# Gathers eight groups ahead instead of three, and edge chunks of half the size, in a two-layer graph network on one core

## The chip, the cores and the metric

The kernel runs on one core of a Trainium2 chip. The metric is device time in microseconds. The engines are PE (TensorE: matmuls, with its weight loads shown as PEld), DVE (VectorE), ACT (ScalarE), POOL (GpSimd) and SP (SyncE, which here only issues transfers). They run their own instruction streams and wait for one another with semaphores.

## The reference, cut to what matters

Two layers of message passing over a graph of 12500 nodes with 412500 edges, sorted by destination. Layer 0 sends a small network over every edge and averages at the destination; layer 1 sums softmax-weighted rows at the destination.

```python
h = relu(layernorm(x))                                   # layer 0
m = relu(concat([h[src], edge_attr]) @ W_msg.T + b)      # 128 + 64 inputs per edge
m = relu(m @ W_msg2.T + b2)
h_neigh = segment_sum(m, dst) / maximum(count, 1)
x = x + concat([h, h_neigh]) @ W_apply.T + b_apply
h = relu(layernorm(x))                                   # layer 1
alpha = softmax of edge_weight within each dst
agg = unit(segment_sum(alpha * h[src], dst))
x = x + layernorm(unit(0.5 * (h @ W_self + agg @ W_nb + biases))) * gamma + beta
```

## The kernel before

Edges are padded to 3224 tiles of 128 and worked on in 806 groups of G = 4 tiles; eight groups make a body, and the bodies are written out one after another. Since the first product is linear, h @ W_n is computed once for every node beforehand and stored as `p_table` in DRAM; the edges then only need its rows.

Per group of layer 0 the work is:

- POOL gathers the rows of the group's 512 source nodes with four indirect transfers (`gather`, L493), 128 rows of 512 bytes each, into `rows_ring`. This ring has eight slots of four tiles, one slot for each k of a body. The source numbers stand in `idx`, two buffers, each for 16 groups.
- PE transposes the four tiles into one of the two banks `ps_m1t` (L1124) and adds the product of the group's 512 edge rows with `we_sb` on top (L1127). The latter's end increments `m1t_in_psum`, which frees the ring's slot.
- ACT takes the relu of it into `m1t_sb` (L581). PE multiplies with `w2` (bias L1062, products L1065), ACT takes the relu again (L587), and PE multiplies by a one-hot matrix (L1065 again), which sums by destination. DVE makes the one-hot matrices (L889) and adds the sums into `acc` (L886). PE handles the second product two groups behind the first and the sums four groups behind.
- SP loads the edge rows, transposed, in chunks into `ef_ring` (`edges0`, L374): two slots, each with 2048 edges (four groups), one on the lower and one on the upper 64 partitions.

Beside this, in layer 0, DVE computes the softmax of the edge weights in scans between bodies, and the last bodies carry the start of the next layer.

Layer 1 gathers rows of `h_table` in the same way; PE multiplies them by weighted one-hot matrices into one of four banks (L1180) and increments `sums1_in_psum`; DVE adds two tiles at once.

In `gather`, `used` is `m1t_in_psum` in layer 0 and `sums1_in_psum` in layer 1. Before the gathers of group n, POOL waits until `used` has reached n + 1 - NEAR, with NEAR = 3. `load_idx` on SP waits for the same counters. For a chunk of edges SP waits until the groups that used its slot are through:

```python
if chunk >= 2:
    sp.wait_ge(S["m1t_in_psum"], 4 * chunk - 4)
```

`later(i)` is true when i is at least 1. `pool_turns` is a semaphore that no engine waits for; before, POOL increments it in the loop that zeroes `acc` between the layers (L507).

Of the kernel before, what the change touches and what calls it, by code (L numbers as in the profile page):

```python
# [31 lines left out]
E = 412500  # L32
DE = 64
G = 4
T = -(-E // (P * G)) * G
EP = T * P
NG = T // G
# [14 lines left out]
LN_EPS = 1e-5  # L52
NORM_EPS = 1e-9
FILLS = -(-T // 512)
NEAR = 3
WS = ["wn", "wa1", "w2", "wa2", "wself", "wnb"]
BS = ["b_msg", "b2", "b_apply", "b_self", "b_nb", "gamma", "beta"]

# [1 line left out]
def gnn(nc, x, edge_t, src_ring, dst_halo, dst_tiles, tile_base, weight_flat, mats, we, rows, out):  # L60
# [6 lines left out]
    with ExitStack() as ctx:  # L67
        def sb(name, shape, dt=F32):
            return ctx.enter_context(nc.sbuf_tensor(name, shape, dt))

        def sem(name):
            return ctx.enter_context(nc.semaphore(name))
# [4 lines left out]
        work = sb("work", [P, (10 * G + T // P + 1) * P])  # L77
# [7 lines left out]
        we_sb = sb("we_sb", [2 * DE, P])  # L85
# [63 lines left out]
        wgt = work[:, 10 * 512:10 * 512 + LEN]  # L149

        m1t_sb, m2_sb = place[6:8], place[8:10]
        ef_ring = [work[DE * n:DE * n + DE, 0:2048] for n in range(2)]

        ring4 = [rows_ring[:, 4 * n:4 * n + 4, :] for n in range(6)]
        normed0, ht0, p_out = ring4[0:2], [flat(r) for r in ring4[2:4]], [flat(r) for r in ring4[4:6]]
# [10 lines left out]
        ps_z, ps_m1t, ps_m2, ps_agg = banks[0:2], banks[2:4], banks[4:6], banks[6:8]  # L166
# [17 lines left out]
            squares_ready norms_in_psum norm_root_ready nb_in_psum u_ready  # L184
            scalar_order unit_arg_ready unit_root_ready var2_ready root2_ready scale2_ready rows2_ready scaled_ready fin_ready""".split()
        S = {n: sem(n) for n in names}
        pair_names = "ht_stored p_stored h2_stored h2_loaded self_stored edges_loaded idx0_loaded idx1_loaded"
        S2 = {n: [sem(f"{n}_{h}") for h in range(2)] for n in pair_names.split()}
        S2 |= {n: [sem(f"{n}_{h}") for h in range(4)] for n in ("self_loaded", "out_stored")}
        s_x = [sem(f"x_loaded_{n}") for n in range(-(-NBATCH // 3))]  # L190
        s_rows = [[sem(f"rows{layer}_gathered_{k}") for k in range(8)] for layer in range(2)]
        s_idx = [S2["idx0_loaded"], S2["idx1_loaded"]]
# [4 lines left out]
        def later(c, lag=1):  # L197

            return not isinstance(c, int) or c >= lag
# [57 lines left out]
        def live(i, k, lag):  # L257

            return not isinstance(i, int) or 0 <= 8 * i + k - lag < NG
# [46 lines left out]
        def _(sp):  # L306
# [61 lines left out]
                    sp.dma_start(xq[0:NREST, NTF, :], x[NTF * P:N, :]).then_inc(S["x_reloaded"], 16)  # L368

            def edges0(i, beside=None):  # L370
                for chunk in range(2 * i, min(2 * i + 2, -(-NG // 4))):
                    if chunk >= 2:
                        sp.wait_ge(S["m1t_in_psum"], 4 * chunk - 4)
                    sp.dma_start(ef_ring[chunk % 2], edge_t[chunk, :, :]).then_inc(S2["edges_loaded"][chunk % 2], 16)  # L374
                if i >= 2 and i % 2 == 0 and i // 2 + 1 < NPAIR:
                    sp.wait_ge(S["m1t_in_psum"], 8 * i)
                    load_idx(0, i // 2 + 1)
                if beside is not None:
                    load_pre(beside)
# [85 lines left out]
        @block.gpsimd  # L465
        def _(pool):
            pool.memset(xq[:, NTF:NT, :], 0.0).then_inc(S["pad_zeroed"], 1)
            pool.memset(ident[:, :], 0.0).then_inc(S["pool_order"], 1)
            pool.iota(iota[:, :], [[1, 2 * P]], base=0, channel_multiplier=0,
                      allow_small_or_imprecise_dtypes=True).then_inc(S["constants_made"], 1)  # L470
            pool.memset(ones_b[:, :], 1.0).then_inc(S["constants_made"], 1)
            pool.memset(onec[:, :], 1.0).then_inc(S["constants_made"], 1)
            pool.memset(eps[:, :], LN_EPS).then_inc(S["constants_made"], 1)
            pool.memset(unit_eps[:, :], 2.0 * NORM_EPS).then_inc(S["constants_made"], 1)
            pool.memset(zeroc[:, :], 0.0).then_inc(S["constants_made"], 1)
            pool.wait_ge(S["pool_order"], 1)
            pool.affine_select(out=ident[:, :], in_=ident[:, :], compare_op=ALU.not_equal, fill=1.0,
                               base=0, pattern=[[-1, P]], channel_multiplier=1).then_inc(S["constants_made"], 1)

            def gather(layer, table, i):  # L480
                used = (S["m1t_in_psum"], S["sums1_in_psum"])[layer]
                pair = i // 2
                turn = (pair + layer) % 2
                if i % 2 == 0:
                    pool.wait_ge(s_idx[layer][turn], 16 * (pair // 2) + 16)
                for h in range(2):
                    for k in range(4):
                        if 8 * i + 4 * h + k >= NEAR:
                            pool.wait_ge(used, 8 * i + 4 * h + k + 1 - NEAR)
                        if not live(i, 4 * h + k, 0):  # L490
                            break
                        for j in range(G):
                            pool.indirect_dma_start(  # L493
                                out=rows_ring[:, 16 * h + G * k + j, :], out_offset=None, in_=table[:, :],
                                in_offset=bass.IndirectOffsetOnAxis(ap=idx[:, turn, 32 * (i % 2) + 16 * h + G * k + j:32 * (i % 2) + 16 * h + G * k + j + 1], axis=0),
                            ).then_inc(s_rows[layer][4 * h + k], 16)

            pool.wait_ge(S["bias_ready"], 1)
            for h in range(2):
                pool.wait_ge(S2["p_stored"][h], 16 * used(2, h))  # L500
                pool.wait_ge(S2["ht_stored"][h], 16 * used(2, h))
            for i in range(NBODY + 1):
                gather(0, p_table, i)

            with pool.Fori(0, NBATCH) as c:
                pool.wait_ge(S["x1_in_psum"], c + 1)
                pool.sem_inc(S["pool_turns"], 1)  # L507
                pool.tensor_copy(acc[:, batch(c)], zeroc[:, :].to_broadcast([P, G * P])).then_inc(S["sums_zeroed1"], 1)
            for h in range(2):
                pool.wait_ge(S2["h2_stored"][h], 16 * used(2, h))  # L510
            for i in range(NBODY + 1):
                gather(1, h_table, i)
# [540 lines left out]
        def _(pe):  # L1053
# [62 lines left out]
            def layer0(i):  # L1116
                for k in range(8):
                    if live(i, k, 0):
                        g, slot = 8 * i + k, k % 2
                        pe.wait_ge(s_rows[0][k], 64 * i + 64)  # L1120
                        if later(g, 2):
                            pe.wait_ge(S["m1t_ready"], g - 1)
                        for j in range(G):
                            pe.matmul(tiles(ps_m1t[slot])[j], rows_ring[:, G * k + j, :], ident[:, :], start=j == 0, stop=False, is_transpose=True)  # L1124
                        chunk, rows_of = k // 4, slice(DE * (k // 4), DE * (k // 4) + DE)
                        pe.wait_ge(S2["edges_loaded"][chunk], 16 * i + 16)
                        pe.matmul(ps_m1t[slot][:, :], we_sb[rows_of, :], ef_ring[chunk][:, k % 4 * 512:k % 4 * 512 + 512], start=False, stop=True).then_inc(S["m1t_in_psum"], 1)  # L1127
                    if live(i, k, 2):
                        g, slot = 8 * i + k - 2, k % 2
                        pe.wait_ge(S["m1t_ready"], g + 1)  # L1130
# [3 lines left out]
                    if live(i, k, 4):  # L1134
                        g, slot = 8 * i + k - 4, k % 2
# [118 lines left out]
```

## Time and profile before

| what | value |
|---|---|
| median of 3 runs | 9613.47 us (9612.92 to 9618.42) |
| profiled execution, own time | 9613.47 us |
| its span, first to last instruction | 9611.7 us |
| PE busy, POOL busy | 6155.9 us, 6169.5 us (64% each) |
| DVE busy, ACT busy | 3553.0 us, 1122.0 us |
| mean granted clock of TensorE | 0.718 |
| gathers | 3224 in each layer, mean 959 and 950 ns |
| edge chunks | 202 transfers of 512 KB |

Layer 0's gathers run from 92.7 to 4907.8 us, those of layer 1 from 4967.7 to 9546.6 us. In a row of instructions, the number in brackets is the idle time of the engine before it, with what ended it; "issue" means that the profile shows nothing it waited for, "remote" that a semaphore's increment ended the wait which the profile can't put down to an instruction. A gather's busy time is that of writing out and starting the transfer, not that of the data.

### The profile page before, as it was taken

The numbers are of one execution on the slowest core, as the hardware profiler recorded it, in microseconds if no ns is written. First come the engines' busy times: TensorE is split into PE (matmuls) and PEld (weight loads), VectorE is DVE, ScalarE is ACT, GpSimd is POOL, SyncE is SP. The second block draws the span as 40 slices with busy tenths as digits, with TensorE's granted clock in tenths as the row PEclk, the third lists the DMA queues.
The fourth block names the chain that finished last, engine by engine and source line by source line (L and its number), as shares of the span: only waits on it lengthen the run. The fifth ranks groups of instructions, "written<-read, shape, count | busy, mean of one in ns | idle before, by whom it ended". The sixth has DMA issues, their size and how long they took to land.

```text
span 9611.7 us, 88594 instructions
## 1 busy us (share of the span) xinstructions
PE 6155.9 (64%) x26549; PEld 4562.7 (47%) x26549; DVE 3553.0 (37%) x12551; ACT 1122.0 (12%) x2108; POOL 6169.5 (64%) x6486
## 2 busy tenths in 40 slices
PE   5777877788888888888864444445444544544545
PEld 4555555555555555555553333333333333333335
DVE  5334333333333333333353333333333333333336
ACT  3111211111111111111130000000000000000002
POOL 4666666666666666666656666666666666666664
PEclk8878887888888888878876666665656565556566
DMA  5222222222333333222222222211111111111112
GB/s 168 68 62 64 68 66 64 69 68 75 79 81 79 80 79 74 68 70 68 68 75 59 59 57 59 54 47 47 47 47 47 47 47 47 47 47 47 47 47 83
DMA packets 353136, 618.73 MB, mean 64 GB/s; under 512 B 125106, under 2 KB 227550, under 8 KB 338846
## 3 DMA queue, kind: packets, MB, share of 16 engines
q0 software_dynamic: 206336, 422.99, 17.3%
q1 hardware_dynamic: 133134, 183.58, 7.6%
q10 hardware_dynamic: 13200, 6.56, 0.2%
q8 instruction: 218, 3.57, 0.2%
q14 instruction: 248, 2.03, 0.1%
HBM read 576.76 MB, written 35.92 MB: 64 GB/s over the span
## 4 chain that ended last, share of the span: by engine, by line
POOL 44%; PE 20%; issue 18%; another core or an unknown queue 10%; DMA 4%; DVE 3%; ACT 1%; SPq 0%; DVEq 0%; ACTq 0%; POOLq 0%
POOL rows_ring L493 44%; PE bank L1065 9%; PE bank L1127 6%; PE bank L1124 3%; DMA rows_ring<-p_table,idx 2%; PE bank L1062 1%; PE bank L1180 1%; DMA rows_ring<-h_table,idx 1%; DVE acc L886 1%; DVE xq L711 0%; DVE acc L711 0%; ACT work L581 0%; DVE acc L999 0%; ACT work L587 0%
## 5 line engine op out<-in xcount | busy, mean ns | idle before, releaser
L493 POOL DMA_INDIRECT rows_ring<-p_table,idx x3224 | 3091.1, 959 | 1815.4 <-issue 861.0
L493 POOL DMA_INDIRECT rows_ring<-h_table,idx x3224 | 3062.3, 950 | 1535.4 <-issue 933.1
L886 DVE TENSOR_TENSOR acc<-acc,bank 128x128 f32 (+1 forms) x4836 | 1578.0, 326 | 5913.5 <-remote 3402.1
L1180 PE MATMUL bank<-work,rows_ring 128*128 128x256 f32 x4832 | 1618.5, 509 | 1811.2 <-DMA rows_ring<-h_table,idx 1679.6
L1180 PEld LDWEIGHTS bank<-work,rows_ring 128*128 128x128 f32 x4832 | 1261.9, 303 | 2164.1 <-DMA rows_ring<-h_table,idx 1824.7
L889 DVE TENSOR_SCALAR onehot<-iota,dloc,coef 128x128 f32<-128x128 f32 x4032 | 1413.3, 363 | 11.5 <-ACT coef L558 9.4
L1065 PE MATMUL bank<-wmat,work 128*128 128x128 f32 x6848 | 1195.4, 316 | 281.6 <-issue 277.8
L1065 PEld LDWEIGHTS bank<-wmat,work 128*128 128x128 f32 x6848 | 1139.3, 228 | 343.1 <-issue 302.8
L1065 PE MATMUL bank<-onehot,work 128*128 128x128 f32 x6448 | 1080.9, 315 | 155.5 <-issue 134.8
L1065 PEld LDWEIGHTS bank<-onehot,work 128*128 128x128 f32 x6448 | 984.6, 229 | 209.9 <-issue 208.5
L1127 PE MATMUL bank<-work,we_sb 64*128 64x512 f32 x1612 | 1067.5, 745 | 19.6 <-issue 19.0
L1124 PE MATMUL bank<-ident,rows_ring 128*128 128x128 f32 x3224 | 620.7, 316 | 379.6 <-DMA rows_ring<-p_table,idx 250.5
L1180 PE MATMUL bank<-onehot,rows_ring 128*128 128x256 f32 (+1 forms) x1616 | 505.4, 482 | 519.3 <-DMA rows_ring<-h_table,idx 459.3
L889 DVE TENSOR_SCALAR work<-iota,dloc,coef 128x128 f32<-128x128 f32 x2416 | 836.2, 393 | 0.0
L581 ACT ACTIVATE work<-bank 128x512 f32<-128x512 f32 x806 | 481.0, 597 | 2927.8 <-remote 2043.7
L1180 PEld LDWEIGHTS bank<-onehot,rows_ring 128*128 128x128 f32 x1616 | 396.6, 286 | 628.7 <-DMA rows_ring<-h_table,idx 503.6
L1124 PEld LDWEIGHTS bank<-ident,rows_ring 128*128 128x128 f32 x3224 | 445.0, 164 | 463.7 <-DMA rows_ring<-p_table,idx 284.1
L587 ACT ACTIVATE work<-bank 128x512 f32<-128x512 f32 x806 | 480.7, 596 | 910.5 <-remote 544.5
L1062 PEld LDWEIGHTS bank<-bias,ones_b 128*128 128x128 bf16 x881 | 87.5, 99 | 770.8 <-issue 681.1
L1062 PE MATMUL bank<-bias,ones_b 128*128 128x512 bf16 x881 | 389.4, 442 | 31.0 <-ACT rows_ring L537 14.8
L644 ACT ACTIVATE work<-acc 128x512 f32<-128x512 f32 x25 | 15.4, 617 | 3310.7 <-DVE acc L886 3305.7
L1127 PEld LDWEIGHTS bank<-work,we_sb 64*128 64x128 f32 x1612 | 276.9, 212 | 194.3 <-issue 193.2
(123 smaller groups left out, 1068.7 us busy)
## 6 DMA issues: line engine op xcount, KB each, us to landing
work<-in_edge_t SPq DMA_DIRECT2D x202, 512.0 KB
rows_ring<-p_table,idx POOLq DMA_INDIRECT x3224
rows_ring<-h_table,idx POOLq DMA_INDIRECT x3224
ht_rows<-rows_ring SPq DMA_DIRECT2D x25, 256.0 KB, 2.3
p_table<-rows_ring SPq DMA_DIRECT2D x25, 256.0 KB, 2.5
work<-ht_rows SPq DMA_DIRECT2D x25, 256.0 KB
h_table<-work ACTq DMA_DIRECT2D x25, 256.0 KB
work<-h_table SPq DMA_DIRECT2D x25, 256.0 KB
```

Source lines behind the costliest of these rows:

```text
L493: pool.indirect_dma_start(out=rows_ring[:, 16 * h + G * k + j, :], out_offset=None, in_=table[:, :], in_offset=bass.IndirectOffsetOnAxis(a ...
L581: act.activation(m1t_sb[slot], ps_m1t[slot][:, :], ACT.Relu).then_inc(S["m1t_ready"], 1)
L587: act.activation(m2_sb[slot], ps_m2[slot][:, :], ACT.Relu).then_inc(S["m2_ready"], 1)
L644: act.activation(squares[c % 2], acc[:, c * G * P:(c + 1) * G * P], ACT.Square).then_inc(S["squares_ready"], 1)
L886: dve.tensor_tensor(win, win, ps_sum[layer][k % slots][:, j * P:(j + span) * P], ALU.add).then_inc(added, 1)
L889: ins = dve.tensor_scalar(hot_slots[layer][k % slots][j], iota[:, 0:width], dloc[:, ds(t, 1)], coef[:, ds(t, 1)], ALU.is_equal, ALU.mult)
L1062: pe.matmul(four(dst), ones_b[:, :], bias_rows(bias), start=True, stop=False)
L1065: ins = pe.matmul(tiles(dst)[t], left[t], right[t] if isinstance(right, list) else right, start=bias is None and n == 0, stop=n == len(pai ...
L1124: pe.matmul(tiles(ps_m1t[slot])[j], rows_ring[:, G * k + j, :], ident[:, :], start=j == 0, stop=False, is_transpose=True)
L1127: pe.matmul(ps_m1t[slot][:, :], we_sb[rows_of, :], ef_ring[chunk][:, k % 4 * 512:k % 4 * 512 + 512], start=False, stop=True).then_inc(S["m ...
L1180: ins = pe.matmul(ps_sum[1][slot][:, first:first + P * (1 + j % 2)], rows_ring[:, G * k + j, :], hot, start=j % 2 == 1, stop=j % 2 == 0)
```

## The change

The constant NEAR goes. From the second body on, the first gather of a group waits until the group eight back has been used, which is when its slot of the ring is free; in the first body nothing is waited for. Each group from the second body on, and the first of all, puts an increment of `pool_turns` ahead of its gathers. The edge ring becomes four slots of 1024 edges (two groups), two on each half of the partitions; there are 403 chunks of 256 KB, each with its own wait.

```diff
-NEAR = 3
-        ef_ring = [work[DE * n:DE * n + DE, 0:2048] for n in range(2)]
+        ef_ring = [work[DE * (n // 2):DE * (n // 2) + DE, 1024 * (n % 2):1024 * (n % 2) + 1024] for n in range(4)]
...
             def edges0(i, beside=None):
-                for chunk in range(2 * i, min(2 * i + 2, -(-NG // 4))):
-                    if chunk >= 2:
-                        sp.wait_ge(S["m1t_in_psum"], 4 * chunk - 4)
-                    sp.dma_start(ef_ring[chunk % 2], edge_t[chunk, :, :]).then_inc(S2["edges_loaded"][chunk % 2], 16)
+                for chunk in range(4 * i, min(4 * i + 4, -(-NG // 2))):
+                    if chunk >= 4:
+                        sp.wait_ge(S["m1t_in_psum"], 2 * chunk - 6)
+                    sp.dma_start(ef_ring[chunk % 4], edge_t[chunk, :, :]).then_inc(S2["edges_loaded"][chunk % 4], 16)
...
                 for h in range(2):
                     for k in range(4):
-                        if 8 * i + 4 * h + k >= NEAR:
-                            pool.wait_ge(used, 8 * i + 4 * h + k + 1 - NEAR)
+                        if later(i):
+                            pool.wait_ge(used, 8 * i + 4 * h + k - 7)
+                        if h + k == 0 or later(i):
+                            pool.sem_inc(S["pool_turns"], 1)
...
-                        chunk, rows_of = k // 4, slice(DE * (k // 4), DE * (k // 4) + DE)
+                        chunk, rows_of = k // 2, slice(DE * (k // 4), DE * (k // 4) + DE)
                         pe.wait_ge(S2["edges_loaded"][chunk], 16 * i + 16)
-                        pe.matmul(ps_m1t[slot][:, :], we_sb[rows_of, :], ef_ring[chunk][:, k % 4 * 512:k % 4 * 512 + 512], start=False, stop=True).then_inc(S["m1t_in_psum"], 1)
+                        pe.matmul(ps_m1t[slot][:, :], we_sb[rows_of, :], ef_ring[chunk][:, slot * 512:slot * 512 + 512], start=False, stop=True).then_inc(S["m1t_in_psum"], 1)
```

The semaphores `edges_loaded` become four, and the edge rows are laid out in DRAM in chunks of 1024.

## Rows read from the trace of the kernel before

**Rows 1.** The page: span, and busy time of the engines.

```profile
span 9611.7 us, 88594 instructions
PE 6155.9 (64%) x26549; PEld 4562.7 (47%) x26549; DVE 3553.0 (37%) x12551; ACT 1122.0 (12%) x2108; POOL 6169.5 (64%) x6486
```

**Rows 2.** The chain of waits that ended last, by line.

```profile
by line: POOL rows_ring L493 43.8%; issue 18.4%; another core or an unknown queue 9.7%; PE bank L1065 8.7%; PE bank L1127 5.6%; PE bank L1124 2.7%; DMA rows_ring<-p_table,idx 2.1%; PE bank L1062 1.3%; PE bank L1180 1.3%; DMA rows_ring<-h_ta
```

**Rows 3.** Busy time by window, one steady stretch of each layer.

```profile
core 0: us, PE busy (x) PEld busy (x) DVE busy (x) ACT busy (x) POOL busy (x), PEclk, DMA share, GB/s
2400.00:4700.00 2300.00, 1884.32 (x9295) 1336.20 (x9294) 776.68 (x3184) 447.67 (x788) 1495.35 (x1576) 0.83 0.31 75
6300.00:9400.00 3100.00, 1468.58 (x4371) 1142.43 (x4370) 1062.46 (x3276) 0.00 (x0) 2071.83 (x2186) 0.60 0.18 47
```

**Rows 4.** Line L493, 2400 to 4700 us: durations, idle time before it.

```profile
L493 POOL DMA_INDIRECT rows_ring<-p_table,idx x1576: 942/947/1049, 2401.0 to 4697.4; - x197
  issue: 419.0, 1367
  remote: 289.7, 154
  PE bank L1127: 95.2, 55
```

**Rows 5.** Line L493, 6300 to 9400 us.

```profile
L493 POOL DMA_INDIRECT rows_ring<-h_table,idx x2186: 942/947/1138, 6300.3 to 9398.8; - x199
  remote: 285.6, 86
  PE bank L1180: 107.7, 37
```

**Rows 6.** Timeline of POOL: first gathers after a pause, three runs.

```profile
2669.47 0.94 POOL L493 DMA_INDIRECT rows_ring<-p_table,idx  x1 [2.02 <-remote]
2681.10 0.95 POOL L493 DMA_INDIRECT rows_ring<-p_table,idx  x1 [1.94 <-remote]
...
2763.10 0.95 POOL L493 DMA_INDIRECT rows_ring<-p_table,idx  x1 [2.02 <-remote]
2780.53 0.95 POOL L493 DMA_INDIRECT rows_ring<-p_table,idx  x1 [2.51 <-remote]
...
7199.88 0.95 POOL L493 DMA_INDIRECT rows_ring<-h_table,idx  x1 [4.18 <-PE bank L1180]
7233.88 0.95 POOL L493 DMA_INDIRECT rows_ring<-h_table,idx  x1 [4.26 <-PE bank L1180]
```

**Rows 7.** Timeline of layer 1: two groups of PE, and DVE.

```profile
7226.26 2.93 PE L1180 MATMUL bank<-work,rows_ring 128*128 128x256 f32 x8 [3.37 <-DMA rows_ring<-h_table,idx]
7231.19 1.57 PE L1180 MATMUL bank<-work,rows_ring 128*128 128x256 f32 x8 [2.00 <-DMA rows_ring<-h_table,idx]
7233.74 0.42 DVE L886 TENSOR_TENSOR acc<-acc,bank 128x256 f32 x1 [7.20 <-PE bank L1180]
```

**Rows 8.** Timeline of layer 0: PE ahead of a release, and ACT.

```profile
2679.41 0.39 PE L1065 MATMUL bank<-wmat,work 128*128 128x128 f32 x2 [1.04 <-issue]
2680.84 0.39 PE L1065 MATMUL bank<-wmat,work 128*128 128x128 f32 x2 [1.03 <-issue]
2681.03 0.60 ACT L581 ACTIVATE work<-bank 128x512 f32<-128x512 f32 x1 [5.18 <-remote]
```

**Rows 9.** Timeline after the last gather of layer 0.

```profile
4915.18 1.05 PE L1065 MATMUL bank<-wmat,work 128*128 128x128 f32 x8
4916.34 0.60 ACT L581 ACTIVATE work<-bank 128x512 f32<-128x512 f32 x1 [1.46 <-PE bank L1065]
```

**Rows 10.** Waits of PE, 2400 to 4700 us: total, times, longest.

```profile
PE bank L1124 <- DMA rows_ring<-p_table,idx: 123.9, 76, 6.2
PE bank L1124 <- issue: 48.4, 69, 4.1
PE bank L1127 <- issue: 12.4, 17, 1.8
```

**Rows 11.** DMA issues: the edge chunks.

```profile
work<-in_edge_t SPq DMA_DIRECT2D x202, 512.0 KB
```

**Rows 12.** Line L507: the increment of pool_turns.

```profile
L507 POOLq EVENT_SEMAPHORE  x25: 17/17/17, 4910.7 to 4948.9; - x25
```

More of the change, by code:

```diff
@@ L186, in gnn @@
         S = {n: sem(n) for n in names}
-        pair_names = "ht_stored p_stored h2_stored h2_loaded self_stored edges_loaded idx0_loaded idx1_loaded"
+        pair_names = "ht_stored p_stored h2_stored h2_loaded self_stored idx0_loaded idx1_loaded"
         S2 = {n: [sem(f"{n}_{h}") for h in range(2)] for n in pair_names.split()}
-        S2 |= {n: [sem(f"{n}_{h}") for h in range(4)] for n in ("self_loaded", "out_stored")}
+        S2 |= {n: [sem(f"{n}_{h}") for h in range(4)] for n in ("self_loaded", "out_stored", "edges_loaded")}
         s_x = [sem(f"x_loaded_{n}") for n in range(-(-NBATCH // 3))]
@@ L1230 @@
     ends = np.pad(dst_pad, 1, constant_values=-1)
-    chunks = -(-NG // 4)
-    edges = np.pad(np.asarray(edge_attr_64), ((0, chunks * 2048 - E), (0, 0)))
+    edges = np.pad(np.asarray(edge_attr_64), ((0, pad), (0, 0)))
     wm, wa = np.asarray(L0_gnn_W_msg_w), np.asarray(L0_gnn_W_apply_w)
@@ L1235 @@
         "x": c(x),
-        "edge_t": c(edges.reshape(chunks, 2048, DE).transpose(0, 2, 1)),
+        "edge_t": c(edges.reshape(EP // 1024, 1024, DE).transpose(0, 2, 1)),
         "src_ring": c(np.pad(src_pad, (0, NPAIR * 64 * P - EP)).reshape(NPAIR, 64, P).transpose(0, 2, 1)),
```

## The prediction

> **What bounds the kernel now.** I read the page's span and engine rows first [rows 1]: no engine is near full, PE and POOL are both at 64%. The chain of waits comes next [rows 2]. It runs through the gathers of POOL (L493) for 43.8% of the span, with 18.4% "issue" behind it. So POOL's stream of gathers sets the pace, and the question is why POOL, the head of the chain, is idle a third of the time. Two stretches of steady work, one per layer, tell it [rows 3]. In layer 0, 1576 gathers, which are 394 groups of four, start in 2300 us: 5.84 us for a group. In layer 1, 2186 gathers (546.5 groups) start in 3100 us: 5.67 us.
>
> One gather takes 0.947 us by the median [rows 4, 5], and the next begins 0.30 us after its end ("issue": 419.0 us over 1367 of them). Unhindered, four gathers take 4 x 1.25 = 5.00 us. The rest is waiting at the first gather of a group: 289.7 + 95.2 = 385 us of 2300 in layer 0, 285.6 + 107.7 = 393 us of 3100 in layer 1. At that place stands `wait_ge(used, ...)`, the wait for the group three back. Scaled to both layers' 806 groups this is what the change can reach: (5.84 - 5.00) x 806 = 677 us and (5.67 - 5.00) x 806 = 540 us.
>
> The next view asks whether PE is really that late, and it is not what one expects. In layer 1, PE works on one group from 7226.26 for 2.93 us and on the next from 7231.19 for 1.57 us, but DVE, which only waits for those sums, first moves at 7233.74 after 7.20 us of idleness, and POOL starts at 7233.88 [rows 6, 7]. What PE has finished is told to the others late, "remote" in the rows. In layer 0 the same is seen from PE's side [rows 8]: two product matmuls, 0.39 us, then 1.03 us of nothing, just before ACT and POOL are both released at 2681.03 and 2681.10. Where no gathers run any more the lateness is gone: PE's product begun at 4915.18 lasts 1.05 us and ACT goes at 4916.34, put down to PE [rows 9]. So PE's increments are late while gathers run.
>
> POOL's idle time follows a rule [rows 6]. After a run of two groups it is 1.94 us (2669.47 to 2681.10), after three 2.51 us (2763.10 to 2780.53), after six 4.26 us (7199.88 to 7233.88). That is 0.80 us plus 0.575 us for each group of the run, or 0.14 us for each gather. Something fills while gathers are issued, at 0.14 us each, and PE's increments come through when POOL has paused long enough to let it empty. A run of r groups then costs 5.00 r + 0.50 + 0.575 r: 5.82 us a group for two, 5.67 for six, in agreement with the 5.84 and 5.67 of the two layers.
>
> **The window of the gathers.** The wait changes from three groups back to eight back, the size of the ring. Removed is a wait, no work: 6448 gathers stay. What POOL does with more room depends on what ends its runs. If the increments still come through only when POOL pauses, POOL runs to the end of the new window once, and from then on may issue as many groups as each pause lets through. In layer 0 PE itself can go only two or three groups past what ACT has evacuated (two banks in ps_m1t), so runs stay at two or three groups. Three groups need 15.0 + 0.5 + 1.73 = 17.2 us, 5.74 a group; the row of such a run has 17.43 us [rows 6]. I take 5.76, -0.08 x 806 = -65 us. The bound on the good side of this mechanism is a run of eight, (40.0 + 0.5 + 4.6) / 8 = 5.64: -161 us. In layer 1 PE can go four groups past DVE's sums; a run of six grows to eight at most, 5.67 to 5.64: -24 us, of which I take -16. Below nothing is not excluded by the row of three groups (17.43 / 3 = 5.81, no gain).
>
> **The extra sem_inc.** From the second body on every group puts one increment of pool_turns ahead of its gathers: with the first body's one and the last body's extra pass 800 in each layer, 1600 in all. The trace has the same instruction at L507: 17 ns on the sequencer [rows 12]. It can pass while the gather before is still running, in the 0.30 us that lie between gathers anyway: 0 us. If that cover is gone it costs up to the 0.30 us of an issue, 480 us. The nearest row is the 17 ns, so I take 0. The wait now stands on this instruction; behind it in POOL's queue are only the four gathers and, every second body, the wait for idx, whose load SP issues after the same count as before.
>
> **The edge chunks.** 202 transfers of 512 KB become 403 of 256 KB [rows 11], the same bytes. A chunk may now be loaded when six groups are still to go until its first use (`2 * chunk - 6`) and not four, so at 5.8 us a group it has 35 us where it had 23. What hides the load is this lead, and L1127, which reads it, waited 12.4 us in 17 places in 2300 us, all "issue" and none put down to a DMA [rows 10]. I take 0; if all of those waits were late edges and went, -25 us over the layer. SP issues twice as many, spread over 4700 us, ahead of loads that have eight groups' time. If the cover were gone a late chunk would hold PE, and POOL behind it.
>
> **The sum.** -65 - 16 + 0 + 0 = -81 us. The profiled execution took 9613.47 us (span 9611.7), which is also the median of the three runs: 9613 - 81 = 9532 us.
>
> **The rivals.** *The window swallows the lateness.* If the increments come through in any case after some time, eight groups (40 us) of room are more than the longest waits of POOL in the steady stretches (4.26 us here), and POOL hardly stops. Layer 1 then runs at POOL's 5.00: -540 us. Layer 0 is held by PE: its waits for gathered rows at L1124 go, 123.9 us or, with its "issue", 172 us of 2300 [rows 10], so 5.40 to 5.52 a group, say 5.46: -306 us. Together 8767 us; with PE quick enough for 5.00 too, 8396 us. For it speaks that POOL in layer 1 does reach six groups in spite of a window of three, so some increments come through while gathers are issued. Against it speaks how exactly the idle time grows with the run.
>
> *It becomes slower by the new instruction.* What fills at 0.14 us for each gather may fill for each further instruction of POOL too. If a sem_inc weighs as much as a gather, 1600 x 0.144 = 230 us come on top and the gain of the runs is lost in it: 9843 us. It decides the sign from 81 / 1600 = 0.05 us each. For it speaks that in layer 1 PE's increments are late although it is only 47% busy (1468.58 of 3100 us) [rows 3], so the thing that fills is a matter of counts, not of work; against it the 17 ns of the row. The Trainium skill, page "NOTIFIC — the notification-queue block", section "Overflow: three behaviours, one of which stalls the engine", says that the records which instructions leave pass through one inner queue, and that when this is full the producers are held. By that rule a longer uninterrupted run and one more recorded instruction both hold PE longer, which is this rival; the trace agrees in so far as PE is late only while gathers run [rows 7, 9], but shows no such queue.
>
> *Nothing changes.* In layer 0 the runs stay at two groups because ACT's two banks and not the window set them, and in layer 1 a run of six is already near its limit: 9613 us within 19.
>
> *PE's clock* comes in through each of these. It is granted 0.83 of full in layer 0 and 0.60 in layer 1 [rows 3]; longer waits in one piece would lower the first. I give it no case of its own.
>
> **How the numbers follow.** Chances: the pace stays bound to the pauses, slightly longer runs, 0.33 (9532, own range 9428 to 9613: both layers at 5.64, or no gain); nothing changes 0.17; the window swallows the lateness 0.17 (8767); slower by the instruction or by longer holds 0.33 (9843). The time is that of the first. The range runs from 8760 to 9850: about half of the fast case's spread below 8767 and half of the slow case's above 9843 stay outside, 0.17 together. A difference of 0.2% (19 us) is about what measurement can tell. Faster: 0.30 of the first case and the 0.17, 0.47. Same: 0.17 and the 0.03 left of the first, 0.20. Slower 0.33.
>
> **What would show it.** In the profile after: POOL's idle time before the first gather of a group, and the lengths of its runs. By my forecast the sum of the waits in the layer 0 stretch stays near 385 us of 2300 with a few more runs of three groups, and layer 1 shows runs of about eight groups with 5.4 us of idleness behind them. If the window swallows the lateness, gathers follow each other at 1.25 us for hundreds of us in layer 1. If the instruction costs, the idle time after a run of two groups grows from 1.94 to about 2.2 us, or 1.25 us between gathers becomes more at the group's start. L1127 waiting for in_edge_t would prove the edge step wrong. I am wrong above all if PE's lateness is no matter of gathers at all, or if PE falls so far behind in long runs that it and not POOL sets the pace.

## The result, and the profile after

The changed kernel takes 9787.18 us (median of four runs, 9776.37 to 9807.34) against 9615.26 us before. The ratio is taken over all thirteen of its runs on record (median 9795.56 us): 1.0185, 95% interval 1.0173 to 1.0199. It is slower, by 1.85%. The profiled execution took 9801.13 us. Lines of the gathers and of PE have moved by one.

The head of the changed kernel's page:

```profile
span 9799.3 us, 90293 instructions
PE 5742.2 (59%) x26549; PEld 4272.5 (44%) x26549; DVE 3525.4 (36%) x12551; ACT 1115.5 (11%) x2108; POOL 6157.6 (63%) x6486
```

Its chain of waits, by line:

```profile
by line: another core or an unknown queue 22.3%; POOL rows_ring L494 19.8%; issue 18.0%; PE bank L1066 14.5%; PE bank L1128 7.0%; PE bank L1125 3.6%; PE bank L1063 2.4%; PE bank L1181 2.1%; DVE acc L887 1.8%; DVE work L890 1.2%; ACT work L5
```

And its two windows, with the columns of [rows 3]:

```profile
2400.00:4700.00 2300.00, 1837.80 (x9058) 1301.89 (x9058) 755.40 (x3089) 431.85 (x766) 1453.24 (x1535) 0.80 0.27 73
6300.00:9400.00 3100.00, 1105.16 (x4350) 917.91 (x4349) 1035.24 (x3258) 0.00 (x0) 2054.94 (x2172) 0.65 0.17 47
```

Against [rows 3] the 2300 us now hold 1535 gathers in place of 1576: 5.99 us for a group and not 5.84. In layer 1 it is 5.71 and not 5.67. PE's granted clock fell from 0.83 to 0.80 in layer 0 and rose from 0.60 to 0.65 in layer 1, so it doesn't explain both. The chain lost half of its POOL share [rows 2] to PE and to increments without an owner, and that alone doesn't say where the time went.

From its first to the end of its last gather, layer 0 takes 4926.4 us in place of 4816.1 and layer 1 4608.3 in place of 4579.8. Between the layers lie 78.7 us where there were 58.9, and behind the last gather 94 where there were 64. The sum is 110 + 28 + 20 + 30 = 188 us. So there are two losses: one at the gathers, one after the last of each layer.

The pauses of POOL, in its timeline (the first gathers of runs; the bracket is the pause):

```profile
2686.77 0.94 POOL L494 DMA_INDIRECT rows_ring<-p_table,idx  x1 [3.24 <-PE bank L1128]
2704.61 0.94 POOL L494 DMA_INDIRECT rows_ring<-p_table,idx  x1 [3.14 <-remote]
...
7207.47 0.94 POOL L494 DMA_INDIRECT rows_ring<-h_table,idx  x1 [6.03 <-remote]
7253.12 0.94 POOL L494 DMA_INDIRECT rows_ring<-h_table,idx  x1 [5.89 <-remote]
```

Layer 0 now goes in runs of three groups (154 of its 315 pauses follow one, before 276 of 396 followed a run of two), layer 1 in runs of eight (8 groups in 45.65 us). The runs of eight were forecast, and for layer 0 "a few more runs of three groups". (Counted here are the pauses over 0.5 us before a group's first gather.) But the pause after three groups is 3.18 us by the median and not 2.54, after two groups 2.42 and not 1.94: 0.5 to 0.6 us more for the same run.

The engines in the timeline at the end of one such pause (2742.04), and then the row of the new instruction's line in the stretch 2741 to 2742 us:

```profile
2741.25 0.60 ACT L588 ACTIVATE work<-bank 128x512 f32<-128x512 f32 x1 [4.38 <-remote]
2741.29 0.29 DVE L887 TENSOR_TENSOR acc<-acc,bank 128x128 f32 x1 [9.84 <-remote]
2742.04 0.94 POOL L494 DMA_INDIRECT rows_ring<-p_table,idx  x1 [3.14 <-remote]
```

```profile
L490 POOLq EVENT_SEMAPHORE  x1: 17/17/17, 2741.3 to 2741.3; - x1
```

ACT, DVE and the increment of `pool_turns`, on which the wait now stands, are let go within 0.05 us of each other. The gather starts 0.75 us later. In the kernel before it started 0.07 us behind ACT (2681.10 against 2681.03 [rows 6, 8]). This is where to look; what it means the experiments had to tell.

The waits of PE in the layer 0 stretch, against [rows 10]: those for gathered rows are gone, as POOL is further ahead, but nothing came of it, since the waits put down to "issue" grew, on these three lines from 271 to 374 us in sum. The first row is one of the kernel before that [rows 10] doesn't have, the others are of the changed kernel.

```profile
PE bank L1065 <- issue: 210.0, 327, 1.8
...
PE bank L1066 <- issue: 253.6, 328, 2.5
PE bank L1125 <- issue: 86.5, 114, 1.8
...
PE bank L1128 <- issue: 33.9, 53, 1.8
```

### The profile page after: what moved, and what is told of

Same layout as the page of the kernel before. It is cut to its first block, busy times and chain, and to the rows that moved or that the text cites. A ratio compares the mean times of both kernels' runs of the same rounds, so it can differ in the third digit from the quotient of the medians.

```text
span 9799.3 us, 90293 instructions
## 1 busy us (share of the span) xinstructions
PE 5742.2 (59%) x26549; PEld 4272.5 (44%) x26549; DVE 3525.4 (36%) x12551; ACT 1115.5 (11%) x2108; POOL 6157.6 (63%) x6486
## 4 chain that ended last, share of the span: by engine, by line
PE 30%; another core or an unknown queue 22%; POOL 20%; issue 18%; DVE 6%; ACT 2%; DMA 1%; SPq 0%; DVEq 0%; POOLq 0%; ACTq 0%
POOL rows_ring L494 20%; PE bank L1066 14%; PE bank L1128 7%; PE bank L1125 4%; PE bank L1063 2%; PE bank L1181 2%; DVE acc L887 2%; DVE work L890 1%; ACT work L582 1%; ACT work L588 1%; DVE onehot L890 1%; DVE xq L712 0%; DVE acc L712 0%; DVE acc L1000 0%
## 5 line engine op out<-in xcount | busy, mean ns | idle before, releaser
L1181 PE MATMUL bank<-work,rows_ring 128*128 128x256 f32 x4832 | 1240.6, 416 | 1800.4 <-DVE work L890 793.1
L1181 PEld LDWEIGHTS bank<-work,rows_ring 128*128 128x128 f32 x4832 | 1013.6, 248 | 2017.8 <-issue 1709.9
L1066 PE MATMUL bank<-onehot,work 128*128 128x128 f32 x6448 | 1134.8, 316 | 318.5 <-issue 308.1
L1066 PEld LDWEIGHTS bank<-onehot,work 128*128 128x128 f32 x6448 | 1005.6, 229 | 381.6 <-issue 378.5
L1181 PE MATMUL bank<-onehot,rows_ring 128*128 128x256 f32 (+1 forms) x1616 | 436.0, 429 | 692.2 <-DVE onehot L890 288.9
L1181 PEld LDWEIGHTS bank<-onehot,rows_ring 128*128 128x128 f32 x1616 | 355.7, 257 | 770.3 <-issue 667.7
```

The source lines that it names most:

```text
L1066: ins = pe.matmul(tiles(dst)[t], left[t], right[t] if isinstance(right, list) else right, start=bias is None and n == 0, stop=n == len(pai ...
L1181: ins = pe.matmul(ps_sum[1][slot][:, first:first + P * (1 + j % 2)], rows_ring[:, G * k + j, :], hot, start=j % 2 == 1, stop=j % 2 == 0)
```

## The experiments

The ratios are to the kernel before, on the chip of that run. On the two chips of e1 to e4 and of e5 to e8 the kernel before took 9711 us, on that of e9 to e12 9614, on that of e13 to e16 9725. Three theories stood at the start: I, the increment fills what the gathers fill; W, the longer window holds PE longer; E, the edge transfers.

**Each part alone.** e1, in `gather`, without the increment and with edge chunks as before:

```diff
-                        if 8 * i + 4 * h + k >= NEAR:
-                            pool.wait_ge(used, 8 * i + 4 * h + k + 1 - NEAR)
+                        if later(i):
+                            pool.wait_ge(used, 8 * i + 4 * h + k - 7)
```

> The kernel before with only the wait of the gathers changed, from three groups back to eight; no further increment of pool_turns, edge chunks as before. Theory I (the instruction: each increment in front of a group fills the same thing that a gather fills): this kernel lacks it, so the longer runs alone are left: 9532 to 9615 us, pauses after a run of two or three groups as before (1.94 and 2.5 us). Theory W (the window: more groups let through at once hold PE longer, and what waits for it): 9700 to 9790 us, pauses after a run of two or three groups of 2.4 and 3.2 us. Theory E (the 201 further edge transfers and their increments): 9532 to 9615 us, as by I.

e2, behind the wait of the kernel before:

```diff
                             pool.wait_ge(used, 8 * i + 4 * h + k + 1 - NEAR)
+                        if h + k == 0 or later(i):
+                            pool.sem_inc(S["pool_turns"], 1)
```

> The kernel before with only the increment of pool_turns put between a group's wait and its gathers; the window stays three. Theory I: between 9700 (+0.05 us for each of 1600) and 9845 us (+0.144 us for each), and the pause after a run of two groups grows from 1.94 to 2.2 to 2.5 us. Theories W and E: 9615 us within 19, pauses as before.

e3 takes the edge hunks of the change alone, e4 all of the change but this:

```diff
-                        if h + k == 0 or later(i):
-                            pool.sem_inc(S["pool_turns"], 1)
```

> The kernel before with only the edge chunks of half the size, in four slots. Theory E: 9650 to 9790 us, all of the loss in layer 0, layer 1 as before (4580 us of gathers). Theories I and W: 9615 us within 19.

> The changed kernel without its increment of pool_turns in front of each group: window of eight and small edge chunks. Theory I: 9532 to 9615 us. Theory W: near the changed kernel, 9700 to 9790 us. Theory E: 9650 to 9790 us, with e3 at the same loss.

| kernel | ratio | 95% interval | layer 0, us a group | layer 1 |
|---|---|---|---|---|
| e1 window of eight | 1.0001 | 0.9991 to 1.0010 | 5.905 | 5.696 |
| e2 increment | 1.0141 | 1.0124 to 1.0158 | 6.029 | 5.786 |
| e3 edge chunks | 1.0003 | 0.9994 to 1.0013 | 5.913 | 5.730 |
| e4 window and chunks | 1.0010 | 1.0000 to 1.0020 | 5.913 | 5.693 |

(The group times are 4 x 2300 and 4 x 3100 divided by the gathers of the two windows.) The increment alone costs 137 us (0.0141 x 9711); W and E fall as causes of it (e1, e3 and e4 are within 0.1% of the kernel before). e1 shows the second loss whole. Its gathers take 4843.5 and 4602.7 us against e3's 4876.5 and 4620.5, 33 and 18 us less; but between the layers it has 80.9 us against 58.9, and at the end 95.3 against 64.1. It gains 51 us and gives back 53. The reading, which no run tests by itself, is that with POOL up to eight groups ahead PE and DVE have more left to do when it ends.

Theory I seemed to have won: 137 / 1600 = 0.086 us for each increment. But a rival fits as well. With the increment in front, the wait no longer stands on the gather. Theory D: what costs is the way from the released increment to the gather behind it, and it is paid once for each pause. e2 has 533 of these, so 0.26 us each net.

**Which of the two.** e5 turns the order round, e6 puts a second increment behind the first, e7 and e9 put in a wait that has long been fulfilled, behind and ahead of the real one, and e8 gives PE the increments.

```diff
+                        if h + k == 0 or later(i):
+                            pool.sem_inc(S["pool_turns"], 1)
                         if 8 * i + 4 * h + k >= NEAR:
                             pool.wait_ge(used, 8 * i + 4 * h + k + 1 - NEAR)
```

> The kernel before with the increment of pool_turns put ahead of the wait and not behind it: the same 1594 instructions and increments as e2, but the wait stands on the group's first gather again, as in the kernel before. Theory I (each increment fills as events of the gathers do): the same loss as e2, ratio 1.014. Theory D (the wait moved off the gather: at each release the gather starts later by the increment and its own issue, 137 us over e2's 533 pauses or 0.26 us each): 1.000.

```diff
                             pool.wait_ge(used, 8 * i + 4 * h + k + 1 - NEAR)
+                        if h + k == 0 or later(i):
+                            pool.sem_inc(S["pool_turns"], 1)
+                            pool.sem_inc(S["pool_turns"], 1)
```

> As e2, but with two increments behind the wait, 3188 in all. Theory I: twice the loss of e2, ratio 1.028, and the pause after a run of two groups grows once more by as much as from e3 to e2 (2.12 to 2.53, so about 2.9 us). Theory D: as e2, 1.014, or 1.006 more where each increment also takes its 17 ns at a release.

```diff
                             pool.wait_ge(used, 8 * i + 4 * h + k + 1 - NEAR)
+                        if later(i):
+                            pool.wait_ge(S["constants_made"], 7)
```

> The kernel before with a second wait in front of each group, for a semaphore that has long had its value, and no increment: one more instruction on the engine's sequencer and no event. If the instruction as such (or its record in the trace) fills: ratio 1.014 as e2. If only the semaphore's increment does: 1.000.

```diff
+                            if j == 0:
+                                ins.then_inc(S["pool_turns"], 1)
...
+                            if j == 1:
+                                ins.then_inc(S["pool_turns"], 1)
```

> The kernel before with one more increment of pool_turns for each group, given to PE's first matmul of the group in both layers, so 1612 increments and no further instruction, none of it on POOL. If increments of any engine share one path: ratio 1.014. If the path is POOL's own or it is instructions that count: 1.000.

```diff
+                        if later(i):
+                            pool.wait_ge(S["constants_made"], 7)
                         if 8 * i + 4 * h + k >= NEAR:
                             pool.wait_ge(used, 8 * i + 4 * h + k + 1 - NEAR)
```

> As e7, with the two waits in the other order: the wait for the count of PE now stands on the separate instruction of the sequencer, and the one that is long fulfilled on the gather. Same instructions as e7, no increment. Theory D (a gather that holds the wait itself starts 0.205 us after what stands ahead of it was let go, a gather behind a released instruction 0.75 us after): ratio 1.013 to 1.015 as e2, and 0.75 us from the released instruction to the gather in the trace. Theory I (an instruction or increment more): 1.000 as e7.

| kernel | PE's count is awaited by | ratio | 95% interval |
|---|---|---|---|
| e5 increment ahead of the wait | the gather | 0.9980 | 0.9970 to 0.9989 |
| e6 two increments | the first increment | 1.0171 | 1.0152 to 1.0190 |
| e7 fulfilled wait behind | the gather | 1.0000 | 0.9990 to 1.0009 |
| e8 1612 increments on PE | the gather | 0.9999 | 0.9989 to 1.0009 |
| e9 fulfilled wait ahead | a separate instruction | 1.0151 | 1.0137 to 1.0165 |

Theory I is dead: e5 has e2's instructions and increments and is 0.2% faster than the kernel before (e10 below shows where the 0.2% come from). e6 costs 0.3% more than e2 where I wanted twice the loss. The pair e7 and e9 is the cleanest: the same instructions, no increment, and 1.5% between them by which of the two holds which wait. They ran on different chips, each beside the kernel before. (Of two waits ahead of an instruction the trace shows the one written first on the instruction and the other on an EVENT_SEMAPHORE of its own.) The timeline at the end of a pause in each, e9 first, with its separate instruction in a row of its own:

```profile
2723.37 0.60 ACT L589 ACTIVATE work<-bank 128x512 f32<-128x512 f32 x1 [5.03 <-remote]
2723.41 0.29 DVE L888 TENSOR_TENSOR acc<-acc,bank 128x128 f32 x1 [15.04 <-remote]
...
2724.13 0.94 POOL L495 DMA_INDIRECT rows_ring<-p_table,idx  x1 [3.70 <-remote]
```

```profile
L491 POOLq EVENT_SEMAPHORE  x1: 17/17/17, 2723.4 to 2723.4; - x1
```

and in e7:

```profile
2726.93 0.60 ACT L583 ACTIVATE work<-bank 128x512 f32<-128x512 f32 x1 [4.54 <-remote]
2727.01 0.95 POOL L495 DMA_INDIRECT rows_ring<-p_table,idx  x1 [2.06 <-PE bank L1129]
2727.06 0.29 DVE L888 TENSOR_TENSOR acc<-acc,bank 128x128 f32 x1 [3.31 <-remote]
```

```profile
L491 POOLq EVENT_SEMAPHORE  x2: 17/17/17, 2715.0 to 2717.3; - x2
...
L491 POOLq EVENT_SEMAPHORE  x1: 17/17/17, 2726.8 to 2726.8; - x1
```

In e9 the gather comes 0.76 us behind ACT, in e7 0.08. So it is throughout: over the pauses of layer 0 in which ACT was released beside POOL, the gather starts 0.75 us behind ACT by the median in e9 and 0.075 us in e7 and in the kernel before; in layer 1 it starts 0.62 us behind DVE in e9 and 0.14 us in e7 and before. The way from the separate instruction that holds the wait to its gather is 0.719 us by the median in layer 0 of e9 (295 cases), 0.754 in e2 and in the changed kernel, and 0.832 in e6 from the first of its two increments.

Where the gather holds the wait itself, the instruction written for the same group is long through. Counted one by one, group 429 of e7 has its separate instruction at 2717.3 us, in the first of the two rows of L491, and its gather at 2727.01. By the median the distance is 9.6 us in layer 0 of e7 and 9.9 in e5. The instruction at 2726.8, 0.205 us ahead of that gather, is that of group 430: POOL's sequencer, which works through its instructions ahead of the gathers, had passed all four gathers of group 429 before the first of them began. As that instruction stands behind those gathers, its coming so late says nothing of what a pause is. (So the 0.205 us in the expectation of e9 is a distance to the next group's instruction.) In e9 the sequencer itself stands at the wait, and the gathers behind it have yet to come. Where POOL doesn't pause, nothing is paid: there the separate instruction of e2 is through 3.8 us ahead of its gather by the median.

The Trainium skill, page "Perfetto Trace Analysis", section "Sequencer-only Instruction (DRAIN, etc)", has an instruction fetched and decoded ahead of its wait, and the sequencer ready to fetch the next one only after it has executed; the trace agrees, with 0.72 us for what lies behind a released instruction and 0.08 for a gather that held the wait itself. What the 0.72 us are made of, no row shows.

The pauses themselves are 0.5 to 0.7 us longer after runs of equal length: in layer 0 of the changed kernel 0.48 and 0.64 after two and three groups, in layer 1 0.47 after six groups (4.18 before, 4.65 in e9) and 0.74 after eight (5.17 in e11 below, 5.91 in the changed kernel).

Not all of it arrives in the time. e9 has 296 + 185 pauses, and 481 x 0.5 = 240 us, but lost 145. It has fewer pauses than the kernel before (396 + 184), since runs of three groups took the place of runs of two. What POOL stands idle before its gathers beyond 0.305 us each tells the net of both: 1386 us before, 1545 us in e9. These 159 us are all of the difference between the two profiled executions (9611.7 and 9772.0 us).

**Undoing it.** The kernel before has the same fault in one group of sixteen, where it waits for the indices as well: there PE's count stands on the separate instruction, 0.719 us ahead of the gather in 27 pauses of layer 0 and 0.696 us in 9 of layer 1. (The expectation of e10 counts 23 in layer 1; in the other 14 the pause is that of the group ahead, whose gather holds its wait itself.) That makes about 36 x 0.5 = 18 us and not 25. e10 changes that order, e11 the order in the changed kernel.

```diff
-                if i % 2 == 0:
-                    pool.wait_ge(s_idx[layer][turn], 16 * (pair // 2) + 16)
...
                             pool.wait_ge(used, 8 * i + 4 * h + k + 1 - NEAR)
+                        if i % 2 == 0 and h + k == 0:
+                            pool.wait_ge(s_idx[layer][turn], 16 * (pair // 2) + 16)
```

> The kernel before with the order of two waits changed: at every 16th group it waits for the indices and for PE's count; in the kernel before the latter stands on an instruction of its own (in 50 of its 582 pauses, 0.72 us from there to the gather), here the former. Theory D: 50 pauses shorter by 0.5 us, 25 us, ratio 0.997 to 0.999. Otherwise 1.000. e5, which also had this order, gave 0.998.

```diff
-                        if later(i):
-                            pool.wait_ge(used, 8 * i + 4 * h + k - 7)
                         if h + k == 0 or later(i):
                             pool.sem_inc(S["pool_turns"], 1)
+                        if later(i):
+                            pool.wait_ge(used, 8 * i + 4 * h + k - 7)
```

> The changed kernel with the increment of pool_turns ahead of the wait in place of behind it: window of eight, small edge chunks, 1600 increments. Theory D: all of the loss goes, ratio 0.998 to 1.001 against the kernel before (e4's 1.001, less e5's 0.002). If window and increment only cost together: 1.005 to 1.018.

e10 took 9602.27 us, 0.9984 (0.9975 to 0.9993), as forecast: a version that beats both kernels, by 12 us. e11 took 9633.55 us, 1.0019 (1.0010 to 1.0028), a little above its range. The changed kernel and e11 differ by the order of two lines alone, and that order takes back nine tenths of the change's loss, 1.66% (1.0185 / 1.0019). What is left against e10 is 31 us. Its gathers take 4796.8 and 4568.2 us where e10's take 4809.6 and 4576.5 (21 less), and its two ends 81.9 and 94.4 where e10's take 58.9 and 63.4 (54 more), 33 in sum.

**Why the window moves nothing.**

```diff
-NEAR = 3
+NEAR = 2
```

> The kernel before with a window of two groups in place of three. If the pauses of POOL are its own (held by what its gathers leave behind, whatever the window), layer 0 keeps its runs of two groups and its 5.91 us a group, the time after the last gathers is 4 to 12 us shorter, and the ratio is 0.998 to 1.003. If the window sets the runs: runs of one group, 0.80 + 0.575 us of pause for each, so 6.07 us a group, ratio 1.02 or more.

Ratio 1.0014 (1.0005 to 1.0023). The windows of e12:

```profile
2400.00:4700.00 2300.00, 1815.88 (x9274) 1300.22 (x9273) 774.16 (x3170) 453.39 (x786) 1485.89 (x1572) 0.85 0.31 75
6300.00:9400.00 3100.00, 1457.70 (x4373) 1134.65 (x4372) 1063.82 (x3276) 0.00 (x0) 2064.49 (x2185) 0.61 0.18 47
```

1572 and 2185 gathers; the kernel before has 1576 and 2186 [rows 3], e11 with a window of eight 1577 and 2191. Two, three or eight groups, the pace is the same within 0.5%. Runs of two groups stay the rule in layer 0 (296 in e12, 296 in e10, 335 in e11); in layer 1 they go from four (e12) to five and six (e10) to seven (e11). The two ends grow with the window: 56.7 and 56.8 us at two, 58.9 and 63.4 at three, 81.9 and 94.4 at eight.

e13 issues three gathers of a group's four, from the second body on, so its output is not the kernel's:

```diff
-                        for j in range(G):
+                        for j in range(G if i == 0 else G - 1):
...
-                        pe.wait_ge(s_rows[0][k], 64 * i + 64)
+                        pe.wait_ge(s_rows[0][k], 48 * i + 64)
...
-                        pe.wait_ge(s_rows[1][k], 64 * i + 64)
+                        pe.wait_ge(s_rows[1][k], 48 * i + 64)
```

> Leaves work out: from the second body on only three of a group's four row gathers are issued (PE reads old rows in the fourth place), everything else as in the kernel before. What does the pause of POOL grow with? If with gathers (0.146 us each): the pause after a run of r groups is about 0.92 + 0.44 r, layer 1 runs at 3.75 + 0.44 + 0.1 = 4.3 us a group, and layer 0 at 4.5 to 5.0, where PE's own 4.8 us of work begin to bind. If with groups (PE's work and events): 0.92 + 0.585 r as before, 4.45 us a group in layer 1.

7527.66 us, 0.7739 (0.7726 to 0.7751). A steady stretch of each layer:

```profile
2000.00:3500.00 1500.00, 1334.80 (x7879) 961.73 (x7880) 654.18 (x2690) 367.75 (x667) 945.51 (x998) 0.97 0.34 84
5000.00:7000.00 2000.00, 1133.97 (x3690) 888.67 (x3691) 894.34 (x2766) 0.00 (x0) 1314.00 (x1383) 0.69 0.17 46
```

4.51 and 4.34 us a group, the values of "grows with gathers" (4.5 and 4.3), and not the 4.45 of the other side in layer 1. The medians of the pauses say it directly: after six gathers 1.79 us and after fifteen 3.13 in e13; in e3, on a chip like it, after eight 2.12 and after twenty 3.92. With the same number of groups, PE's work and PE's increments the same, the pause is shorter by 0.16 us for each gather left out. All four lie near 0.8 us plus 0.16 for each gather. A group's fourth gather is worth 1.25 us by itself, and leaving it out saves 1.40 us a group in layer 0 (5.91 in e3, 4.51 here). PE's granted clock rose as well, to 0.97 in layer 0 from 0.83 in e3.

e14 waits once for four groups, e15 gives PE more to do, and e16 has a window of four. e14 and e16 also have e10's order of waits, whose lines are not shown again.

```diff
-                        if 8 * i + 4 * h + k >= NEAR:
-                            pool.wait_ge(used, 8 * i + 4 * h + k + 1 - NEAR)
+                        if k == 0 and later(2 * i + h, 2):
+                            pool.wait_ge(used, 8 * i + 4 * h - 4)
```

> The kernel before with one wait for every four groups (for all but the last four issued) in place of one for each, and the order of e10. If POOL's runs are set by how often it waits: runs of four in layer 0, 5.0 + (0.92 + 4 x 0.585 - 0.305) / 4 = 5.74 us a group against 5.9, about 65 us less, ratio 0.993. If they are set by what PE can get done and reported between two pauses (two groups), POOL waits for two pauses' worth and loses: 1.00 to 1.02.

```diff
+                        for _ in range(4):
+                            pe.matmul(tiles(ps_m1t[slot])[0], rows_ring[:, G * k, :], ident[:, :], start=True, stop=True, is_transpose=True)
                         for j in range(G):
```

> The kernel before with four more transposes of the group's first tile on PE in layer 0 (49 to 53 matmuls a group), layer 1 untouched. If PE stands still because so many of its instructions (about 100 between two releases) have left something that is not taken away while gathers run: fewer groups between releases, pauses longer or runs shorter, 5.9 to 6.0 us a group in layer 0, ratio 1.003 to 1.01. If PE's count of instructions is of no matter, the added 4 x 0.2 us hide: 1.000. Layer 1 as before either way.

```diff
-NEAR = 3
+NEAR = 4
```

> The order of waits of e10 with a window of four groups in place of three, the smallest lengthening. By e1 (layer 1 gains 0.034 us a group at a window of eight and the time after the last gathers gives it back) no difference to e10: 0.997 to 1.000.

e14: 10487.87 us, 1.0781 (1.0763 to 1.0799), outside both forecasts, its sign that of the second. Layer 0 runs four groups as told and then pauses 7.64 us (median of 197), 6.95 us a group. That is far above the 3.4 us that 0.8 + 16 x 0.16 would give, so the rule doesn't hold there. The reading that PE here must finish and report four groups in one pause fits, but is not tested. e15: 1.0024 (1.0014 to 1.0033). The pause after two groups is 2.19 us against e3's 2.12, and layer 0's gathers take 4902.2 us against 4876.5: 3224 further matmuls cost 23 to 25 us, so PE's count matters little. e16: 0.9978 (0.9968 to 0.9987), no different from e10.

## Why the prediction was wrong

It forecast 9532 us, faster; 9787 was measured, inside its range but on the other side of no change. By its steps:

- **POOL's pauses set the pace, and their rule.** Right for runs of two groups and more. The 0.14 us for each gather stood the test of e13 (0.16 on that chip): it is gathers, not groups, that the pause grows with. Not all pauses follow it: after one group they are 1.81 us in layer 0 of the kernel before, where the rule gives 1.4; in its layer 1, 47 of 184 come after five groups and last 1.62 us, where it gives 3.7; and e14's are twice as long. That something "fills" is not shown.
- **The window.** Runs in layer 1 grew from six to eight and the pace there gained: 5.67 to 5.64 forecast, e1 against e3 5.730 to 5.696. In layer 0 the forecast gain of 0.08 us a group was not there in the steady stretch: e1 against e3 0.008, e11 against e10 on 1577 and 1579 gathers nothing. Of the 33 us that e1's gathers gained on e3's there, 24 fall in the first 100 groups. The runs of two stayed; the runs of three in the changed kernel came with the longer pause, not with the window (172 of them in e2 with a window of three, 21 in e1 with one of eight). And a term was missing: the work left when POOL ends, 50 us more in the changed kernel, cancels what the gathers gain in e1 (51 against 53). This term was mis-sized by leaving it out; the sum for the window is 0 and not -81.
- **"The extra sem_inc ... so I take 0."** This is the step that failed. The prediction saw the 17 ns [rows 12] and that the instruction can pass while the gather before it runs, which is true (e5, e7). It even wrote that "the wait now stands on this instruction", and then asked only what is queued behind it. The question was when the gather behind it can start once the wait is over. At each of the 444 pauses of the changed kernel that takes 0.73 to 0.75 us, and the pause is 0.5 to 0.7 us longer for it. In the time it is 1.41% (e2) to 1.75% (the change against e4, 1.0185 / 1.0010 - 1). The bound of 0.30 us for a lost cover was too small for each place and set at too many places; its 480 us in all were not reached.
- **The rival "slower by the new instruction"** gave 9843 us and had 0.33. Its sign and rough size came out; its mechanism, that an increment fills like a gather, is refuted by e5, e7 and e8. That the sign came out is luck as far as the mechanism goes. The rival leaned on the Trainium skill, page "NOTIFIC — the notification-queue block", section "Overflow: three behaviours, one of which stalls the engine", by which a full inner queue holds the engines that leave records. The runs don't show such a hold by the count of records: 1498 further recorded instructions, all on POOL, cost nothing (e7, 90092 in place of 88594, ratio 1.0000), and e15's 3224 matmuls with their weight loads, 6448 records on PE, 0.24%.
- **The other rivals.** The window did not swallow the lateness (e1, e11). "Nothing changes" is what the window and the chunks did, each alone.
- **The edge chunks at 0.** Right: e3 1.0003.
- **What would show it.** It named the idle time after two groups growing from 1.94 to about 2.2 us as the sign that the instruction costs. It grew to 2.42.
- **The range.** Half of 0.17 and half of 0.33 are 0.25 outside it, not the 0.17 that it states.

What stays open is why the pause grows with the gathers, and so what, if anything, fills. Each gather counts its rows' semaphore up by 16; whether these increments are what holds PE's back wasn't tried. Nor was a gap of 0.15 us between gathers, which might keep the pause from growing.

## What to carry to other kernels

Where an engine really stops at a wait, the wait should stand on the instruction that has to start first, not on a cheap one in front of it: 17 ns of duration became 0.5 to 0.7 us for each stop. An increment written ahead of the wait for the late count cost nothing (e5), nor did a second, fulfilled wait written behind it (e7). Among several waits the one that comes last in time should be the one that the work instruction itself holds, which here is the one written first. A window that lets a producer run further ahead than the pace needs can lose at its end what it gains on the way, as here 53 against 51 us, so its price is read in the stretch after the last transfer.

## What the runs showed of the hardware that wasn't expected

- A gather whose wait stands on a separate instruction starts 0.70 to 0.75 us after that is released, and 0.75 us behind ACT, released in the same moment (e9); one that holds the wait starts 0.07 to 0.08 us behind ACT (e7, and before).
- POOL's sequencer works ahead of the gathers: in e7 and e5 a group's separate instruction without an open wait is through 9.6 and 9.9 us ahead of a gather that pauses.
- POOL's pause after runs of two and three groups in layer 0 is about 0.8 us plus 0.14 to 0.16 us for each gather since the last one, whatever the window (two, three, eight groups).
- Three gathers for each group in place of four took 22.6% off the time, more than the quarter of the gathers' 1.25 us that was left out (1596 x 1.25 = 1995 of 2198 us).
- The same kernel before took 9614 us on one chip and 9711 to 9725 us on three others. Pauses after two groups were 1.94 us in the kernel before and in e10, on chips of the first kind, and 2.1 in e3, e7 and e8 on the others.
